# Attention in a fused attention and expert kernel: older rows' output work moved into each tile's first key block

**Profile.** One profiled execution on the slowest core, in us unless ns is written; L12 is line 12 of the kernel. 1 busy time (PEld: TensorE's weight loads), 2 busy tenths in 40 slices (PEclk: granted clock), 3 DMA queues, 4 the chain that ended last, 5 costly groups with the idle time before them and its releaser, 6 DMA issues. The chain is left out here.

```text
span 798.3 us, 14650 instructions
## 1 busy us (share of the span) xinstructions
PE 673.0 (84%) x4638; PEld 616.2 (77%) x4639; DVE 484.0 (61%) x992; ACT 333.6 (42%) x724; POOL 399.7 (50%) x494
## 2 busy tenths in 40 slices
PE   0879976028999896899999989988999999979993
PEld 0778865018999795768888868877999999979992
DVE  3386685892111121649887789856778765756770
ACT  1246253012233231253343433217677565657761
POOL 2431320003454445135655555645669676857865
PEclk9999999558999997899999999999999999999997
DMA  7584940402999863990010002019585662661223
GB/s 235 121 215 73 292 173 14 125 1 72 312 333 324 261 165 55 322 316 14 27 41 26 27 28 81 2 30 371 162 233 151 217 170 46 206 188 35 42 35 36
DMA packets 91599, 111.29 MB, mean 139 GB/s; under 512 B 9568, under 2 KB 80608, under 8 KB 91136
## 3 DMA queue, kind: packets, MB, share of 16 engines
q1 hardware_dynamic: 71952, 87.58, 34.7%
q0 software_dynamic: 11392, 13.99, 9.5%
q10 hardware_dynamic: 8176, 8.71, 3.9%
HBM read 93.57 MB, written 17.32 MB: 139 GB/s over the span
## 5 line engine op out<-in xcount | busy, mean ns | idle before, releaser
L1581 POOL TENSOR_TENSOR hidl<-sums,hidh 128x512 fp32r<-128x512 f32 x40 | 52.2, 1305 | 77.1 <-ACT hidh L1777 77.1
L1401 POOL DMA_INDIRECT nG<-ytab,gi x51 | 81.1, 1590 | 15.0 <-issue 13.9
L1993 POOL DMA_INDIRECT out<-nyg,si x51 | 81.0, 1589 | 13.9 <-issue 13.9
L2128 ACT ACTIVATE nh<-npH,c_sb 128x288 f32<-128x288 f32 x128 | 64.0, 502 | 43.0 <-PE npH L2064 42.3
L122 POOL TENSOR_TENSOR held<-ones 128x1 f32<-128x1 f32 x117 | 32.7, 279 | 87.1 <-DMA acc<-myg,si 31.7
L925 ACT ACTIVATE mhT<-c_pr,b_sb 128x128 f32<-128x128 f32 x128 | 36.6, 368 | 88.6 <-PE c_pr L907 88.6
L1902 DVE SCALAR_TENSOR_TENSOR xc<-pY,W,xc 128x264 f32<-128x264 f32 x160 | 67.3, 484 | 0.0
L1654 PE MATMUL pU<-xparts,gparts 128*128 128x512 f32 x240 | 64.2, 403 | 2.2 <-DVE xparts L1833 2.2
L1654 PE MATMUL pG<-xparts,gparts 128*128 128x512 f32 x240 | 64.3, 404 | 1.7 <-ACT sums L1762 1.7
L907 PEld LDWEIGHTS c_pr<-mXT,w_sb 128*128 128x128 f32 x512 | 59.6, 192 | 1.7 <-DVE mXT L938 0.9
L1665 PE MATMUL pY<-dparts,hidh 128*128 128x264 f32 x320 | 60.4, 284 | 0.0
(11 more groups left out here) (424 smaller groups left out, 1853.4 us busy)
## 6 DMA issues: line engine op xcount, KB each, us to landing
w_sb<-in_w SPq DMA_DIRECT2D x32, 1024.0 KB, 8.5
w_sb<-in_v SPq DMA_DIRECT2D x30, 1024.0 KB, 9.2
bias_sb<-in_bias SPq DMA_DIRECT2D x4, 1024.0 KB, 13.3
gw<-in_wgate SPq DMA_DIRECT2D x17, 128.0 KB, 2.2
gw<-in_wup SPq DMA_DIRECT2D x17, 128.0 KB, 2.3
acc<-zrow ACTq DMA_DIRECT2D x1, 2056.0 KB, 22.6
sums<-acc SPq DMA_DIRECT2D x4, 514.0 KB, 5.9
x_sb<-in_x SPq DMA_DIRECT2D x1, 2048.0 KB, 10.8
```

The source lines that it names most:

```text
L1401: pool.indirect_dma_start(G[:, n], None, ytab, bass.IndirectOffsetOnAxis(ap=gi3[:, n:n + 1], axis=0)).then_inc(gathered, 16)
L1581: pool.tensor_tensor(hidl[:, s % 2], hid[:, s % 2], hidh[:, s % 2], ALU.subtract).then_inc(lo_ready, 1)
L1993: pool.indirect_dma_start(result, bass.IndirectOffsetOnAxis(ap=si3[:, u, n:n + 1], axis=0), yg[:, u, n], None, bounds_check=B * N - 1, oob ...
L2128: act.activation(h[:, c], pH[:, c % HBANKS, 0:WIDE], ACT.Gelu_apprx_tanh, bias=c1_sb[:, e, c:c + 1]).then_inc(gelu_done, 1)
```

**Timings so far.**

| | us |
|---|---|
| median of 3 runs | 803.0 (802.32 to 808.64) |
| profiled execution, own time | 800.1 |
| profiled execution, span | 798.3 |
| opening and keys/values, to the first query product | 0 to 35.5 |
| attention of three tiles, to the last value product | 35.5 to 124.5 |
| last row sets, to the next stage | 124.5 to 138.4 |
| everything behind (experts) | 138.4 to 798.3 |

**Reference program.**

```python
q = (xn @ Wq).reshape(b, n, H, DH).transpose(0, 2, 1, 3) * scale
kv = xn @ Wkv
k, v = (kv[..., :DH], kv[..., DH:])
k = jnp.concatenate([nk, k], axis=1)          # null key, null value
v = jnp.concatenate([nv, v], axis=1)
sim = jnp.einsum('bhid,bjd->bhij', q, k) + bias
sim = jnp.where(causal_mask, neg, sim)
sim = jnp.where(mask_p[:, None, None, :], sim, neg)
attn = jax.nn.softmax(sim, axis=-1)
out = jnp.einsum('bhij,bjd->bhid', attn, v).transpose(0, 2, 1, 3).reshape(b, n, INNER)
out = layernorm(out @ Wo, g_out)
...
rms = jnp.sqrt(jnp.mean(xf * xf, axis=-1, keepdims=True) + EPS)
xn = xf / rms * norm_weight
logits = xn @ router_weight.T + router_bias
```

**Change tried.** The next tile's query product follows the last value product at once. The turning of the finished tile's heads moves into `queries`, behind the query copies; its projection, the norms, and the turning, routing and keeping of the row set before it move into the first key block of the tile. That block has a program of its own (`first`), apart from the loop over later blocks. The first block starts O and the sum of weights from `nv` and `ALPHA`. Row set 0 is a row of zeros, row set 1 the dead one: the opening loses the product for `unseen`, and O holds the null value when the first tile starts. The dead rows and the zeroing of `acc0` are issued in tile 1 instead of tile 0. The product for the null key's scores moves from POOL to DVE. Behind the last tile two row sets are finished.

```diff
         def live_tiles(eng, name, on_tile, on_keys=None, after=None, apart=False):
...
-                            on_tile(b, qt, eng.snap(nq))
-                        if on_keys:
+                            on_tile(b, qt, eng.snap(nq), eng.snap(nk))
+                        if apart:
+                            on_keys(b, qt, first, eng.snap(nq), eng.snap(nk), True)
+                            eng.reg_add(nk, nk, 1)
+                            with eng.If(first < qt):
+                                with eng.Fori(first + 1, qt + 1) as kt:
+                                    on_keys(b, qt, kt, eng.snap(nq), eng.snap(nk), False)
+                                    eng.reg_add(nk, nk, 1)
+                        elif on_keys:
...
             def keys_values_dve(dve):
...
+                dve.wait_ge(att_in, 16 * ATT_LOADS)
+                dve.tensor_copy(O[:], repeat(nv[:], H)).then_inc(o_ready, 2)
+                dve.memset(row[:], 0.0).then_inc(f_step, FSTEP)
+                dve.wait_ge(wq_in, 16)
+                dve.tensor_tensor(sc[:].rearrange("p h (k d) -> p k h d", k=KD), wq_sb[:].rearrange("p k (h d) -> p k h d", d=DH),
+                                  nkb[:].unsqueeze(1).unsqueeze(1).to_broadcast([P, KD, H, DH]), ALU.mult).then_inc(wn_parts, 1)
                 dve.wait_ge(wn_parts, 1)
                 dve.tensor_reduce(wn[:], sc[:].rearrange("p h (k d) -> p k h d", k=KD), AX, ALU.add).then_inc(wn_done, 1)
-                dve.wait_ge(unseen_done, 1)
-                dve.wait_ge(att_in, 16 * ATT_LOADS)
-                dve.tensor_copy(unseen[:], pn[:, 0:D]).then_inc(unseen_kept, 1)
-                dve.wait_ge(unseen_kept, 1)
...
             def keys_values_pe(pe):
...
-                pe.wait_ge(nv2_ready, 1)
-                pe.transpose(pn[:, 0:P], nv2[:].rearrange("p a d -> p (a d)"), ident[:]).then_inc(nv2_turned, 1)
-                pe.wait_ge(nv2_kept, 1)
-                pe.wait_ge(wo_in, 16)
-                for c in range(FC):
-                    ins = pe.matmul(pn[:, 0:D], nv2T[:], wo_sb[:, c], start=(c == 0), stop=(c == FC - 1))
-                ins.then_inc(unseen_done, 1)
...
                 @block.tensor
...
+                        pe.wait_ge(wn_done, 1)
+                        pe.wait_ge(k_done, done(nk * 2))
                         for k in range(KD):
                             ins = pe.matmul(pO[:, 1, 0:H], xcol[:, k], wn[:, k], start=(k == 0), stop=(k == KD - 1))
                         ins.then_inc(null_done, 1)
-                        busy(pS[:, 3, 0:P], 4)
-
-                    def keys(b, qt, kt, nq, nk):
-                        pe.wait_ge(q_done, done(nq))
+                        for half in range(2):
+                            pe.wait_ge(q_ready, nq * 2 + half + 1)
+                        turn_heads(nq)
+
+                    def keys(b, qt, kt, nq, nk, first):
+                        pe.wait_ge(q_done, done(nq) if first else done(nq + 1))
...
-                        busy(pT[:, 1, 0:P], 28)
+                        if first:
+                            pe.wait_ge(sc_ready, done(nk * 4 + 5))
+                            turn_row(nq)
+                            project(nq)
+                            pe.wait_ge(sc_ready, done(nk * 4 + 6))
+                            route(nq)
+                            busy(pT[:, 1, 0:P], 4)
+                        else:
+                            busy(pT[:, 1, 0:P], 28)
...
                             turn(g)
+                            if first and g == 1:
+                                pe.wait_ge(f_step, nq * FSTEP + FSTEP + NORMED)
                             weigh(g - 1)
                         weigh(3)
-
-                    def after(b, qt, nq, nk):
-                        pe.wait_ge(sc_ready, done(nk * 4 + 4))
-                        turn_row(nq)
-                        busy(pS[:, 3, 0:P], 14)
-                        turn_heads(nq + 1)
-                        route(nq)
-                        busy(pS[:, 3, 0:P], 4)
-                        turn_logits(nq)
-                        project(nq + 1)
...
+                        if first:
+                            turn_logits(nq)
...
+                    pe.wait_ge(k_done, done(blocks * 2))
+                    pe.wait_ge(q_done, done(tiles))
+                    turn_heads(tiles)
                     turn_row(tiles)
+                    project(tiles)
                     route(tiles)
                     turn_logits(tiles)
+                    busy(pT[:, 1, 0:P], 8)
+                    pe.wait_ge(q_done, done(tiles + 1))
+                    turn_row(tiles + 1)
+                    route(tiles + 1)
+                    turn_logits(tiles + 1)
 
                 @block.scalar
...
+                    def rows_out(n, at):
+                        with act.If(n > 0):
+                            with act.If(n < 2):
+                                act.wait_ge(f_step, FSTEP + FSTEP)
+                                act.activation(xrow[:], row[:], ACT.Copy).then_inc(dead_copy, 1)
+                                act.wait_ge(dead_copy, 1)
+                                act.dma_start(table[0:B * N, 0:D].rearrange("(t p) d -> p t d", p=P),
+                                              repeat(xrow[:], T)).then_inc(dead_rows, 16)
+                                act.wait_ge(zeroed, 1)
+                                act.dma_start(acc0.rearrange("(t p) d -> p t d", p=P), repeat(zrow[:], T)).then_inc(acc0_zero, 16)
+                        with act.If(n > 1):
+                            act.wait_ge(dead_rows, 16)
                         act.wait_ge(f_step, n * FSTEP + FSTEP)
-                        act.dma_start(to, rows).then_inc(row_out, 16)
...
-                    def queries(b, qt, nq):
-                        act.activation(mv[:, 8:9], ones[:, 0:1], ACT.Sqrt)
...
-                        root(nq)
-                        dead_rows_out(nq)
...
+                        heads_high(nq)
+                        columns(nq)
+                        rows_out(nq, slot)
...
                     def after(b, qt, nq, nk):
-                        columns(nq)
-                        act.wait_ge(ot_done, nq * 2 + 4)
-                        act.activation(OT[:, FC // 2:FC].rearrange("p c q -> p (c q)"), pT[:, 1], ACT.Copy).then_inc(ot_high, 1)
-                        dead_logits(nq)
-                        act.wait_ge(dead_rows, 16)
-                        rows_out(nq, table[ds(act.snap(last) * P, P), 0:D], row[:])
-                        act.reg_mov(last, b * QT + qt)
...
+                        root(nq)
+                        with act.If(nq > 0):
+                            with act.If(nq < 2):
+                                dead_logits()
...
                 @block.vector
...
-                    def queries(b, qt, nq):
-                        dve.wait_ge(ot_done, nq * 2 + 2)
-                        dve.memset(st[:, LEN], 1.0).then_inc(q_step, 1)
-                        dve.tensor_copy(O[:], repeat(nv[:], H)).then_inc(q_step, 1)
-                        norms(nq, nq + 1)
+                    def queries(b, qt, nq, nk):
                         dve.wait_ge(null_done, done(nq + 1))
                         dve.scalar_tensor_tensor(st[:, MAX], pO[:, 1, 0:H], DH ** -0.5, nullb[:], ALU.mult, ALU.add).then_inc(q_step, 1)
-
-                    def keys(b, qt, kt, nq, nk):
+                        turned(nq)
+
+                    def keys(b, qt, kt, nq, nk, first):
...
                         put(17, dve.tensor_copy(st[:, MAX], st[:, TMAX]))
...
+                        if first:
+                            first_norm(nq)
+                            router(nq)
...
+                        if first:
+                            dve.wait_ge(ot_done, 2 * nq + 2)
+                            put(18, dve.tensor_tensor(O[:], repeat(nv[:], H), bcast(st[:, ALPHA], DH), ALU.mult))
+                            put(19, dve.tensor_copy(st[:, LEN], st[:, ALPHA]))
+                        else:
+                            put(18, dve.tensor_tensor(O[:], O[:], bcast(st[:, ALPHA], DH), ALU.mult))
+                            put(19, dve.tensor_tensor(st[:, LEN], st[:, LEN], st[:, ALPHA], ALU.mult))
+                        weights(2)
+                        weights(3)
+                        if first:
+                            second_norm(nq)
...
                             dve.tensor_tensor(mine, mine, pO[:, half], ALU.add).then_inc(k_done, 1)
+                        if first:
+                            keep(nq, slot)
 
                     def after(b, qt, nq, nk):
...
-                        turned(nq + 1)
-                        router(nq)
-                        keep(nq)
-                        dve.reg_mov(last, b * QT + qt)
...
+                        rows(nq)
+                        dve.reg_mov(slot, slot_next)
+                        dve.reg_mov(slot_next, b * QT + qt)
...
+                    turned(tiles)
```

(118 more changed lines are left out.)

63 lines of the change are left out of this document (26 added, 37 removed).

**Predicted.** No engine was full: a chain through all engines set the time, TensorE's clock mostly full. Gains 13.2 + 3.2 less charges 4.8, 2, 2, 2.5 and 2 gave 3.1 us gained: 800 us, range 794.5 to 805.

**Effect.** Change in run time: +0.98%.

The changed kernel takes 812.06 us (median of 20 runs, 804.26 to 819.52); the kernel before takes 803.85 us beside it (20 runs, 798.84 to 808.64). The ratio is 1.0098, with a 95% interval of 1.0076 to 1.0120: slower by about 8 us, where 800 was forecast. The profiled execution took 812.16 us, with a span of 810.4 and a mean granted clock of 0.923 (before: 0.947).

The account below looks back on a forecast made before the run.

Parts of the forecast that it names:

- 2 us in all for the move of the large issues and the copies of the dead logits: Tile 1, ahead of its exponentials: 2.13 us dead-row issue on ScalarE, and dead-logit copies falling on the next query copies; 2 us lost.
- 3.2 gained: Opening: without the 6.09 us product holding the first transpose until 25.7, with the normalised row ready near 22.5, 3.2 us gained.
- 3 us gain of the forecast: Whole kernel: gains of 13.2 and 3.2 us less all charges leave 3.1 us gained.
- The tile boundaries: Two boundaries between three query tiles: some 6.5 us each instead of 13.1, as the query product starts at once; 13.2 us gained.
- 1.6 us charged for each first block: Each tile's first block: turn, projection and route take 5.2 us where 3.3 us of filler stood; three tiles, 4.8 us lost.
- 2 us for turning heads ahead of the first scores: First tile: it now also turns heads before its scores; 2 us lost.
- 2.5 us for the later block's own program, cold: The only later block: its program is then cold and waits for the router's last copy; 2.5 us lost.
- The tail, 2 us charged: Behind the last tile, 13.9 us before: it handles two row sets in new code; 2 us lost.
- This reaches the end: Phases behind attention start from its end, their weights having landed, so the 3.1 us gained reaches the kernel's end: 800 us.
- The sentence on how it could end slower: Cold code in first block, later block and tail, and dead rows holding ScalarE: some 8 us more than charged, 808 us.

**Why the forecast was wrong.**

The forecast was 800 us, 3 us faster; the measured time is 812.06 against 803.85, 8.2 us slower and outside the range of 794.5 to 805.

**The main cause: one small transfer issued behind two large ones on ScalarE.** The change moved the 2 MB of dead rows and the 2 MB of zeros from tile 0 to tile 1, and there the tile's own 128 KB row transfer comes directly behind them. Its issue took 7.49 us, ScalarE could not start its exponentials, and TensorE waited 10.05 us where it had waited 0.89: tile 1 took 24.9 us instead of 13.4. The forecast charged 2 us in all for the move of the large issues and the copies of the dead logits, and this is the step that failed: it priced the transfers one by one, by the issue times of a kernel in which the next ScalarE transfer came 20 us later, and did not ask what stands right behind them. For the two large issues alone 2 us was near: with the small transfer issued first, its issue fell to 0.35 us and the wait to 3.18 us, 2.3 more than before. The other 6.9 us of the wait came with the third issue. The ratio fell from 1.0098 to 1.0057 with that order, by less than the trace would give (3.3 us against 6.2), and within the noise of the two ratios. The clear reading in time comes from the kernel before: with the two large transfers moved its ratio was 0.9984, and with a third, unread transfer of 128 KB behind them 1.0076, 7.4 us more. That a full queue holds the issuing engine is the reading that fits both; the depth of the queue was not measured. The long issue ended 9.0 to 10.5 us after the start of the first large issue, in three traces, and the first large transfer had landed 7.8 to 8.2 us after its issue. The Trainium skill says in "DMA: Bandwidth & Descriptors", section "Issuing engines are not separate DMA queues", that starting transfers from several engines saves only the sequencer's time to initiate them, "which is usually small relative to the DMA itself". Here that time was 7.49 us for a transfer of 128 KB whose like was issued in 0.38 us before: the traces do not agree with "usually small" where 4 MB were issued just ahead on the same engine.

**The second cause: the first query product fell into a stretch at the lower clock.** The forecast counted the removal of a 6.09 us product from the opening as 3.2 us won, since the first normalised row stood ready before it ended. The key and value tiles did start 2.1 us earlier, but the query product started only 0.4 us earlier, and took 6.73 us instead of 3.83, at a granted clock of 0.64 of 2.4 GHz between its start and the first scores, against 1.00 in the kernel before. The first scores came 3.4 us later than before. The step that failed is "3.2 gained": the lead of 2.1 us was down to 0.4 at the query product, and what the clock might do without that work was left out. That the clock made the product slow is shown. With 24 transposes of the identity in the opening the query product took 3.83 us again and the ratio fell from 1.0098 to 1.0051, again within the noise of the two ratios. That the missing product made the clock fall is only likely: without it, transposes or not, each of five traces has a stretch at the lower level in the opening; with it two of three have none, and the third has one of about 3 us that took the query product to 5.42 us. The transposes did not hold the clock up either: it was at the lower level from about 25 to 35 us with them, over the short pieces ahead of the query product, where it cost less.

The Trainium skill's "TensorE: Matmul & The Clock Gate", section "What's actually happening", puts it as "the default state is throttled, and activity releases the throttle". The traces agree in part: behind the idle start of the changed kernel the first five transposes took 1.27 us and the next five 0.74. But the granted clock of the profile reads 1.00 there and goes to 0.50 only between 34 and 36 us, when TensorE had worked in pieces for 11 us. The Trainium skill's same page says in "Part 4: PE-mode transpose" that a transpose does not count as busy in the same way and that full clock does not engage for it. In the tail the runs differ: with 16 transposes in a gap of 1.9 us the granted clock stayed at 1.00 and the projection took 3.72 us instead of 5.33, and the measurement decides.

**With both repaired the slowdown is gone:** 804.16 us, ratio 1.0006 (0.9973 to 1.0038). The two edits together give back 7.4 us of the 8; which of the two weighs more is read from the traces (6.2 and 2.7 us at the start of the next stage), as the times alone (3.3 and 3.8 us) do not tell them apart. The 3 us gain of the forecast did not appear even so.

The other terms, one by one:

- The tile boundaries, forecast at 13.2 us won: measured 6.0 + 7.4 = 13.4. This step was right, in mechanism and in size.
- 1.6 us charged for each first block: tile 2 shows 1.1 us over both its blocks, and tile 0 came out 1.6 us shorter, with no wait for the exponentials where it had been 2.98 us behind the large issues. Overcharged.
- 2 us for turning heads ahead of the first scores: from the end of the query product to the scores it took 1.7 us (43.52 less 41.82), against 0.8 before (40.11 less 39.34): 0.9.
- 2.5 us for the later block's own program, cold: none. The block with its wait took 15.3 us in both kernels.
- The tail, 2 us charged: measured 3.8, with the clock at 0.72. With 16 transposes in its gap, on top of both repairs, the tail was 1.8 us shorter in the trace; the rest is left to the second row set, which no run isolated.
- "This reaches the end": the attention ends 4.6 us later in the trace, the whole is 8.2 us slower by the medians. The two cannot be set against each other to the microsecond, as the part behind the attention differs by 7 us between single traces. The repaired kernel shows the same sign, 2.6 us ahead at the end of the attention and level at the end. Moving only the large transfers, which also makes the expert weights load later, did not slow the kernel before (0.9984). Whether the change costs anything behind the attention stays open.

The sentence on how it could end slower named 808 us, and the dead rows holding ScalarE beside cold code. ScalarE was held, but by the transfer behind the large ones and not by their traffic beside the bias load; cold code did not show.

**What to carry to other kernels.**

When a transfer moves, look at what the same engine issues right behind it: an issue of 0.4 us became 7.5 us behind 4 MB, in front of the work that the whole kernel waited for. Issue the small transfer first, or keep compute that is waited for off the engine that issues large ones. Before removing TensorE work that nothing waits for, look in the trace at where the granted clock falls without it: a stretch at the lower level cost 2.9 us on the query product and less on the short pieces ahead of it. Filling a gap with transposes kept the clock in the tail, but only moved the slow stretch in the opening.

**What the runs showed of the hardware.**

- A ScalarE transfer of 2048 KB and one of 2056 KB were issued in 0.41 and 2.08 to 2.09 us, a third of 128 KB directly behind them in 7.49, 7.37 and 6.46 us in three kernels; 18 to 20 us later, or ahead of them, the same 128 KB took 0.35 to 0.38 us. The long issue ended 9.0 to 10.5 us after the first large one had begun, whose data had landed 7.8 to 8.2 us after its issue.
- Behind 16 transposes of the identity, in a gap of 1.9 us, the tail's projection took 3.72 us instead of 5.33 and the granted clock stayed at 1.00. In the opening 24 of them did not do that: three traces with them have the clock at its lower level over some of the key and value tiles, and their query products took 3.83, 3.83 and 5.18 us, against 6.73 and 6.78 without them.
- The first query product of one program differs with the execution: 3.83 us in the trace of the kernel before, 5.42 us in a kernel whose edit acts only in tile 1.
- The same program differs by several us from run to run (797 to 816 us over 35 runs of the kernel before), more than either repair is worth alone.
